# A state-space chunk in three plan steps and a router in two, with a new order of steps

**Profiler page.** One profiled execution on the slowest core, in us unless ns is written; L12 is line 12 of the kernel. 1 busy time (PEld: TensorE's weight loads), 2 busy tenths in 40 slices (PEclk: granted clock), 3 DMA queues, 4 the chain that ended last, 5 costly groups with the idle time before them and its releaser, 6 DMA issues. The chain is left out here.

```text
span 414.4 us, 4823 instructions
## 1 busy us (share of the span) xinstructions
PE 326.2 (79%) x1734; PEld 164.0 (40%) x1734; DVE 285.6 (69%) x587; ACT 159.3 (38%) x227; POOL 77.1 (19%) x73
## 2 busy tenths in 40 slices
PE   4899999968788879544578459864889979899992
PEld 2535545645554434100223334422335544344440
DVE  1958898866556653699997797999585736445334
ACT  1325554361352356723242814532243362522220
POOL 5420003330200000019930003452200000000000
PEclk9968999996789899665588665585599999999998
DMA  7930000111020000000000000000000000000001
GB/s 257 426 138 2 2 2 2 52 14 13 2 22 5 0 1 0 0 0 0 2 1 0 0 2 2 0 0 2 0 0 1 2 2 0 0 0 2 0 1 51
DMA packets 12616, 10.39 MB, mean 25 GB/s; under 512 B 8880, under 2 KB 11056, under 8 KB 12464
## 3 DMA queue, kind: packets, MB, share of 16 engines
q1 hardware_dynamic: 12592, 10.08, 7.6%
HBM read 9.55 MB, written 0.52 MB: 24 GB/s over the span
## 5 line engine op out<-in xcount | busy, mean ns | idle before, releaser
L1205 ACT ACTIVATE silu<-psum 128x512 f32<-128x512 f32 x42 | 24.9, 596 | 80.0 <-PE psum L680 66.9
L1306 POOL TENSOR_TENSOR rstd<-var_eps,half 128x4 f32<-128x4 f32 x14 | 14.2, 1016 | 219.4 <-DVE var_eps L904 219.3
L729 PE MATMUL psum<-bc_parts,sel_b 96*128 96x512 bf16 x64 | 29.3, 570 | 24.5 <-DVE q_heads L1080 19.4
L636 PE MATMUL psum<-hidden,pack_moe 128*128 128x512 f32 x84 | 45.0, 621 | 2.1 <-DVE hidden L1013 1.1
L1033 DVE TENSOR_TENSOR hidden<-silu,psum 128x512 f32<-128x512 f32 x32 | 22.0, 686 | 34.4 <-ACT silu L1205 34.2
L864 DVE TENSOR_REDUCE neg_max<-psum 128x8 f32<-128x1024 f32 x32 | 38.2, 1219 | 7.7 <-PE psum L494 7.5
L1072 DVE TENSOR_TENSOR_SCAN k_heads<-decay,k_heads 128x1024 f32<-128x1024 f32 x16 | 38.0, 2372 | 1.5 <-ACT decay L1253 1.0
L672 PE MATMUL psum<-x_t,pack_moe 128*128 128x512 f32 x64 | 35.2, 633 | 2.6 <-DVE k_heads L1067 1.2
L1253 ACT ACTIVATE decay<-att_t,neg_a 128x508 f32<-128x508 f32 x32 | 21.1, 711 | 19.5 <-DVE k_heads L1072 19.4
L636 PEld LDWEIGHTS psum<-hidden,pack_moe 128*128 128x128 f32 x84 | 16.2, 198 | 23.8 <-issue 16.5
L729 PEld LDWEIGHTS psum<-bc_parts,sel_b 96*128 96x128 bf16 x64 | 5.9, 120 | 45.0 <-DVE q_heads L1080 28.1
(11 more groups left out here) (191 smaller groups left out, 607.0 us busy)
## 6 DMA issues: line engine op xcount, KB each, us to landing
pack_moe<-in_pack_moe SPq DMA_DIRECT2D x1, 3076.0 KB, 17.4
ctx_sb<-in_ctx_t SPq DMA_DIRECT2D x2, 512.0 KB, 9.1
pack_moe<-in_pack_moe SPq DMA_DIRECT2D x1, 968.0 KB, 10.1
rows_sb<-in_rows SPq DMA_DIRECT2D x1, 896.0 KB, 7.1
x_tok<-in_x SPq DMA_DIRECT2D x2, 256.0 KB, 3.5
decay<-in_ik_row SPq DMA_DIRECT2D x1, 512.0 KB, 8.2
v_space<-in_taps_row SPq DMA_DIRECT2D x1, 512.0 KB, 4.5
v_heads_x<-in_v_ctx SPq DMA_DIRECT2D x8, 64.0 KB, 2.8
```

The lines of the kernel that those rows point to most:

```text
L636: mm(slot[3], w[:, k * 128:(k + 1) * 128], hidden[n % 3][:, :], start=k == 0, stop=k == blocks - 1).then_inc(hidden_used, 1)
L729: last = mm(dst[:, i, :], sel32_b[0:96, row:row + 1].broadcast_to([96, 128]), bc_parts[g][:, :], start=True, stop=True)
L1205: sc.activation(silu[n % 2][:, :], slot[4 + k % 2][:, 0, :], ACT.Silu).then_inc(silu_ready, 1)
```

**Timings so far.**

- Median of 3 runs: 418.33 us (418.12 to 418.72)
- Profiled execution, own time: 416.21 us
- Its span: 414.4 us
- Mean granted TensorE clock: 0.841
- TensorE busy: 326.2 us, 79%
- VectorE busy: 285.6 us, 69%
- ScalarE busy: 159.3 us, 38%
- GpSimd busy: 77.1 us, 19%

**Computes.**

```python
x = _layernorm(x + self_attention(x))                      # 1, 16 heads
x = _layernorm(x + cross_attention(ctx, x))                # 2, 8 heads
x = _layernorm(x + _L0_ffn_ref(x, ...))                    # 3, 2 shared and 16 routed experts, top 2
x = _layernorm(x + _L1_attn_ref(x, ...))                   # 4, state space
x = _layernorm(x + masked_attention(ctx, x))               # 5, 8 heads
x = _layernorm(x + _L1_ffn_ref(x, ...))                    # 6, 8 experts, top 2

# 4: the selective scan; 128 channels d, 16 states n, 128 positions l
dA = exp(einsum('bdl,dn->lbdn', delta, A))
dBu = einsum('bdl,bnl,bdl->lbdn', delta, Bm, u)
h = dA_t * h + dBu_t ; y_t = einsum('bdn,bn->bd', h, C_t)

# 3 and 6: the router
probs = softmax(x @ wg.T); topk_w, topk_idx = top_k(probs, 2)
expert_w = sum(one_hot(topk_idx) * (topk_w / sum(topk_w)))
# 6: every expert is computed for every token and weighted by expert_w
out = einsum('te,teh->th', expert_w, einsum('tei,ehi->teh', silu(h1) * h3, w2))
```

**Change tried.** The state-space chunk was one plan step; it becomes three: drive (`b`, with the B rows and the decays), scan (`n`) and read-out (`c`, with the C rows and GpSimd's additions). The semaphore `bc_used` becomes `b_used` and `c_used`. VectorE's router is cut where it waits for ScalarE's exponential, into `route` and `gates`. The second experts (layer 6) are computed densely, as before. PLAN is written anew over its whole length; the code below shows it from the last part of layer 2 on. In the earlier part, steps of layers 1 and 2 of both groups are in another order, and `delta_weights`, `taps`, `tables` and `keys` of layer 5 stand at other places.

```diff
         decay_ready, scanned, starts_ready = sem("decay_ready"), sem("scanned"), sem("starts_ready")
-        bc_used, y_sum_ready, y_ready = sem("bc_used"), sem("y_sum_ready"), sem("y_ready")
+        b_used, c_used = sem("b_used"), sem("c_used")
+        y_sum_ready, y_ready = sem("y_sum_ready"), sem("y_ready")
         vector_step, scalar_step, pool_step = sem("vector_step"), sem("scalar_step"), sem("pool_step")
         stored = sem("stored")
 
...
         def steps_of(layer, g):
 
-            if layer in MOE:
-                return [("block", layer, g, k) for k in range(MOE[layer][1])]
-            return [("chunk", layer, g, c) for c in range(CHUNKS)]
+            return [("block", layer, g, k) for k in range(MOE[layer][1])]
 
         def item(names, layer, g):
 
             def named(name):
                 if name.isdigit():
                     return steps_of(layer, g)[int(name)]
+                if layer == 4 and name[1:].isdigit():
+                    return {"b": "drive", "n": "scan", "c": "read"}[name[0]], layer, g, int(name[1:])
                 if name[1:2].isdigit():
                     b = int(name[1])
                     return {"s": ("scores", layer, g, 2 * b + (name[2:] == "b")), "m": ("maxima_t", layer, g, b),
@@ -292,43 +293,46 @@
...
-        PLAN += item("norm", 2, 1) + item("2", 3, 0) + item("route", 3, 1) + item("3 4 finish", 3, 0)
-        PLAN += item("gate_rows", 3, 1) + item("project", 3, 0) + item("0", 3, 1) + item("norm", 3, 0)
-        PLAN += item("1", 3, 1) + item("mamba_in", 4, 0) + item("2", 3, 1) + item("mamba_dt mamba_ln", 4, 0)
-        PLAN += item("3 4", 3, 1) + item("0 1 2 3 4 5", 4, 0) + item("project finish", 3, 1)
-        PLAN += item("6 mamba_z", 4, 0) + item("norm", 3, 1) + item("7 finish", 4, 0) + item("mamba_in", 4, 1)
-        PLAN += item("project", 4, 0) + item("mamba_dt", 4, 1) + item("norm", 4, 0) + item("prepare", 5, 0)
-        PLAN += item("mamba_ln", 4, 1) + item("s0a s0b s1a s1b m0", 5, 0) + item("0", 4, 1)
-        PLAN += item("m1 e0a e0b", 5, 0) + item("1", 4, 1) + item("w0 e1a", 5, 0) + item("2", 4, 1)
-        PLAN += item("e1b t0", 5, 0) + item("3", 4, 1) + item("w1 t1", 5, 0) + item("keys", 5, 1)
-        PLAN += item("project", 5, 0) + item("4", 4, 1) + item("norm", 5, 0) + item("mamba_z 5", 4, 1)
-        PLAN += item("route", 6, 0) + item("6", 4, 1) + item("gate_rows 0 1", 6, 0) + item("7", 4, 1)
-        PLAN += item("2", 6, 0) + item("finish", 4, 1) + item("3 4", 6, 0) + item("project", 4, 1)
-        PLAN += item("5", 6, 0) + item("norm", 4, 1) + item("6", 6, 0) + item("prepare", 5, 1)
-        PLAN += item("7", 6, 0) + item("s0a s0b s1a", 5, 1) + item("8", 6, 0) + item("m0", 5, 1)
-        PLAN += item("9", 6, 0) + item("s1b e0a e0b m1 e1a w0 e1b t0", 5, 1) + item("10", 6, 0)
-        PLAN += item("w1", 5, 1) + item("11", 6, 0) + item("t1 project", 5, 1) + item("12", 6, 0)
-        PLAN += item("norm", 5, 1) + item("13", 6, 0) + item("route", 6, 1) + item("14 15", 6, 0)
-        PLAN += item("gate_rows", 6, 1) + item("finish", 6, 0) + item("0 1 2 3 4 5 6", 6, 1)
-        PLAN += item("project", 6, 0) + item("7 8 9 10 11 12 13 14 15 finish project", 6, 1)
-        PLAN += item("norm", 6, 0) + item("norm", 6, 1)
...
+        PLAN += item("project", 2, 1) + item("2 3", 3, 0) + item("norm", 2, 1) + item("4 finish project", 3, 0)
+        PLAN += item("route", 3, 1) + item("norm", 3, 0) + item("mamba_in", 4, 0)
+        PLAN += item("gates gate_rows 0", 3, 1) + item("mamba_dt mamba_ln", 4, 0) + item("1 2", 3, 1)
+        PLAN += item("b0 n0", 4, 0) + item("3 4", 3, 1) + item("b1", 4, 0) + item("project", 3, 1)
+        PLAN += item("c0 n1", 4, 0) + item("finish", 3, 1) + item("c1 b2 n2 c2 b3", 4, 0) + item("norm", 3, 1)
+        PLAN += item("n3 c3 b4 n4", 4, 0) + item("mamba_in", 4, 1)
+        PLAN += item("c4 b5 n5 c5 b6 n6 mamba_z b7 c6 n7 c7 finish", 4, 0) + item("mamba_dt mamba_ln", 4, 1)
+        PLAN += item("project", 4, 0) + item("b0 mamba_z", 4, 1) + item("norm", 4, 0) + item("prepare", 5, 0)
+        PLAN += item("n0 c0", 4, 1) + item("s0a s0b s1a m0", 5, 0) + item("b1", 4, 1) + item("s1b e0a", 5, 0)
+        PLAN += item("n1", 4, 1) + item("e0b", 5, 0) + item("b2", 4, 1) + item("m1", 5, 0) + item("c1", 4, 1)
+        PLAN += item("w0", 5, 0) + item("n2", 4, 1) + item("e1a", 5, 0) + item("c2 b3 n3", 4, 1)
+        PLAN += item("e1b w1 t0", 5, 0) + item("b4", 4, 1) + item("t1 project", 5, 0) + item("c3", 4, 1)
+        PLAN += item("norm", 5, 0) + item("n4", 4, 1) + item("route gates", 6, 0) + item("b5", 4, 1)
+        PLAN += item("gate_rows", 6, 0) + item("c4", 4, 1) + item("0", 6, 0) + item("n5", 4, 1)
+        PLAN += item("1", 6, 0) + item("b6 c5 n6", 4, 1) + item("2", 6, 0) + item("c6 b7 n7", 4, 1)
+        PLAN += item("3 4", 6, 0) + item("c7 finish", 4, 1) + item("5", 6, 0) + item("project", 4, 1)
+        PLAN += item("6", 6, 0) + item("norm", 4, 1) + item("7", 6, 0) + item("prepare", 5, 1)
+        PLAN += item("8", 6, 0) + item("s0a s0b s1a", 5, 1) + item("9", 6, 0)
+        PLAN += item("m0 s1b e0a m1 e0b e1a w0 e1b t0", 5, 1) + item("10", 6, 0) + item("w1", 5, 1)
+        PLAN += item("11", 6, 0) + item("t1 project", 5, 1) + item("12", 6, 0) + item("norm", 5, 1)
+        PLAN += item("13", 6, 0) + item("route gates", 6, 1) + item("14 15", 6, 0) + item("gate_rows 0", 6, 1)
+        PLAN += item("finish", 6, 0) + item("1 2", 6, 1) + item("project", 6, 0)
+        PLAN += item("3 4 5 6 7 8 9 10 11 12", 6, 1) + item("norm", 6, 0)
+        PLAN += item("13 14 15 finish project norm", 6, 1)
...
-            def chunk(g, c):
+            def spread(g, c, s, first_row, used):
+
+                dst = claim(s, ("spread", g, c, s), used, g * CHUNKS + c + 1)
+                for i in range(NS):
+                    row = first_row + c * NS + i
+                    last = mm(dst[:, i, :], sel32_b[0:96, row:row + 1].broadcast_to([96, 128]), bc_parts[g][:, :],
+                              start=True, stop=True)
+                last.then_inc(full[s], 1)
+
+            def drive(g, c):
                 if c == 0:
                     pe.wait_ge(bc_parts_ready, g + 1)
-                for kind in range(2):
-                    unit, s = 2 * c + kind, 4 + kind
-                    dst = claim(s, ("bc", g, unit), bc_used, g * NSTATE + unit + 1)
-                    for i in range(NS):
-                        row = kind * NSTATE + c * NS + i
-                        last = mm(dst[:, i, :], sel32_b[0:96, row:row + 1].broadcast_to([96, 128]), bc_parts[g][:, :],
-                                  start=True, stop=True)
-                    last.then_inc(full[s], 1)
+                spread(g, c, 4, 0, b_used)
+
+            def read_out(g, c):
+                spread(g, c, 5, NSTATE, c_used)
...
                                      .broadcast_to([128, 2, G, experts]), ALU.is_equal))
                 then(v.tensor_tensor(picked[:, 0, :, 0:experts], picked[:, 0, :, 0:experts],
                                      picked[:, 1, :, 0:experts], ALU.add))
-                dve.wait_ge(gate_exp_ready, m)
+
+            def gates_of(layer, g):
+
+                experts = MOE[layer][0]
+                lg = logits[:, :, 0:experts]
+                full_shape = [128, G, experts]
+                dve.wait_ge(gate_exp_ready, route_rank(layer, g))
...
-            def chunk(g, c):
+            def drive_scan(g, c):
                 n = g * CHUNKS + c
                 if c:
                     dve.wait_ge(scanned, n)
-                dve.wait_ge(full[4], nth["bc", g, 2 * c])
+                dve.wait_ge(full[4], nth["spread", g, c, 4])
                 v.tensor_tensor(drive[g], slot[4], delta_u[g].unsqueeze(1).broadcast_to([128, NS, T]), ALU.mult
-                                ).then_inc(bc_used, 1)
-                dve.wait_ge(bc_used, 2 * n + 1)
-
+                                ).then_inc(b_used, 1)
+
+            def scan(g, c):
+                n = g * CHUNKS + c
+                if c:
+                    dve.wait_ge(c_used, n)
+                dve.wait_ge(b_used, n + 1)
                 dve.wait_ge(decay_ready, n + 1)
                 v.tensor_tensor_scan(state[g].rearrange("p n l -> p (n l)"),
                                      decay[c % 2][:, :, :].rearrange("p n l -> p (n l)"),
                                      drive[g].rearrange("p n l -> p (n l)"), 0.0,
                                      ALU.mult, ALU.add).then_inc(scanned, 1)
-                dve.wait_ge(scanned, n + 1)
+
+            def read_out(g, c):
+                dve.wait_ge(scanned, g * CHUNKS + c + 1)
                 if c >= 2:
                     dve.wait_ge(y_sum_ready, g * (CHUNKS - 1) + c - 1)
-                dve.wait_ge(full[5], nth["bc", g, 2 * c + 1])
-                v.tensor_tensor(read[g][c % 2], slot[5], state[g], ALU.mult).then_inc(bc_used, 1)
+                dve.wait_ge(full[5], nth["spread", g, c, 5])
```

(64 more changed lines are left out.)

**Predicted.** VectorE was taken to bound the state-space stretch and TensorE the end, so only waits and tail work could be recovered. 418.3 - 8 - 2.6 - 1 + 2.6 = 409.3 us; predicted 409.5 us, range 401 to 418 us.

**Effect.** The edit saved 2.8% of the run time.

The new kernel takes 405.04 us (median of 4 runs, 404.41 to 408.46) against 418.23 us for the kernel before on the same chip: a ratio of 0.972, 95% interval 0.964 to 0.979. The profiled execution took 405.1 us, its span is 403.3 us, against 416.21 and 414.4 us before. So the two traces differ by 11.1 us, and the medians by 13.2 us.

A forecast was written before the change was run, and what follows sets the result against it.

The forecast's parts named there:

- Who bounds the kernel: Whole kernel: VectorE limits the state-space stretch, busy 19.73 of 20 us from 180 us; TensorE the end, 20.00 of 20.
- Two named waits, of which 8 of 13.3 us were to come back: VectorE in the middle: 7.4 us behind a silu and 5.9 us for spread rows; 8 of these 13.3 us come back.
- The tail, 2.6 us for one block: Six instead of five layer 6 blocks before the second group's state-space projection take 2.6 us out of the saturated tail.
- The split router, 1 us: Splitting the router may save about 1 us more, given as an estimate.
- Two more function loads at 2.6 us: ScalarE alternates decays and silus more finely; two more function switches are charged, a loss of 2.6 us.
- The order of layers 1 and 2, nothing: The new order of the steps of layers 1 and 2 was counted as zero.

**Why the prediction was right in direction, and where it was wrong.**

**The main cause.** The kernel gained 13.2 us because the plan was put in a new order from group 0's state-space projection on: with that part put back into the old order, and the new order kept ahead of it, the kernel took 416.3 us (ratio to before 0.998). By equal work done, the traces, which differ by 11.1 us, place 7.2 us where group 1's state space runs beside attention 5 and the first expert blocks (78.8 to 71.6 us), and 2.7 us in the tail, which has one expert block less (100.54 to 97.85 us). Seven traces agree on the first of these: 71.6 to 73.3 us in the four with the new order there, 78.1 to 79.1 us in the three with the old one. The rest of the order helps it: the old order up to group 1's time-step work, with the new one behind it, gave 1.4% of the 2.8%.

**What the split is for.** The split of the chunk permits the new order and is worth nothing alone: with the drive moved ahead in the old order the kernel took 417.5 us beside 416.1 us, while the new order with scan and read-out side by side took 434.3 us, and with whole chunks 443.9 us. Scan and read-out together keep a PSUM slot filled for as long as the scan takes, and an expert block that needs it stops TensorE for 4.0 us; such waits came to 8.6 us with the two side by side and to 1.9 us in the new kernel.

**What is open in the 7.2 us.** VectorE idles 4.4 us less there and is busy 2.75 us less. TensorE does not idle less (18.8 against 19.1 us); its matmuls took 52.5 instead of 60.0 us, at a granted clock of 0.74 instead of 0.66. VectorE's waits end when matmuls and the silus behind them end, so the higher clock can be a cause of its shorter waits as well as a consequence of the order, and no run separates the two. The clock alone does not set the length: with group 1's input late this stretch took 72.7 us at 0.79, and with the routers joined 71.6 us at 0.76. The prediction had no term for the clock.

**Who bounds the kernel.** The prediction had VectorE bounding the state-space stretch and TensorE the end. That held: VectorE was busy 19.67 us of the 20 from 180 us on, TensorE 20.00 us of the 20 from 360 us on.

**Two named waits, of which 8 of 13.3 us were to come back.** This step failed, and it was the largest term of the sum. VectorE's wait for a silu at the input of group 0's state space grew from 7.4 to 8.4 us, since ScalarE still does Gelu, a function load and silu in order, and group 1's gates ahead of it took VectorE only 2 us; the waits for spread rows went from 5.9 to 3.4 us, but 1.5 us came up at the read-out. The total stayed at 13.3 us. The prediction took the largest waits of one profile for the ones that the new order would remove. What it removed was spread over many: in the middle stretch 4.4 us of idle time, among it 2.3 us behind silus and 1.9 us behind spread rows (2.5 us at the drive went, 0.6 us at the read-out came), and 2.75 us of busy time, which a prediction that let the change recover waits alone had left out. That its 409.5 us came within 4.5 us of the measured 405.0 us is in good part luck.

**Where that busy time went.** Five VectorE operations of the middle stretch took 6.7 us before and 3.6 us after, at the same sizes: one scan 3.12 against 2.28 us, the sum of attention 5 1.30 against 0.69, a shift 0.92 against 0.19, a comparison 0.79 against 0.23 and the variance offset 0.58 against 0.17 us. Before, four of the five ran beside a GpSimd addition and the last beside a GpSimd TENSOR_SCALAR. Before, VectorE and GpSimd:

```profile
263.09 3.12 DVE L1072 TENSOR_TENSOR_SCAN k_heads<-decay,k_heads 128x1024 f32<-128x1024 f32 x1
268.13 1.30 DVE L936 TENSOR_TENSOR h_tok<-att,x_tok 128x512 f32<-128x512 f32 x1
```

```profile
262.80 1.27 POOL L1319 TENSOR_TENSOR x_res<-x_res,h_tok 128x512 f32<-128x512 f32 x1
...
267.62 1.26 POOL L1316 TENSOR_TENSOR h_tok<-q_heads 128x512 f32<-128x512 f32 x1 [3.55 <-DVE q_heads L1080]
```

After, the same two operations:

```profile
262.12 0.69 DVE L947 TENSOR_TENSOR h_tok<-att,x_tok 128x512 f32<-128x512 f32 x1
268.69 2.28 DVE L1093 TENSOR_TENSOR_SCAN k_heads<-decay,k_heads 128x1024 f32<-128x1024 f32 x1
```

The overlap did not go away with the new order; its cost moved. Before, the addition at 262.80 us was already running when the scan began, and the scan took 3.12 us and the addition 1.27 us. In the new kernel a scan started first, and it took 2.29 us and the addition 3.25 us:

```profile
252.43 2.29 DVE L1093 TENSOR_TENSOR_SCAN k_heads<-decay,k_heads 128x1024 f32<-128x1024 f32 x1
```

```profile
252.54 3.25 POOL L1345 TENSOR_TENSOR h_tok<-q_heads 128x512 f32<-128x512 f32 x1 [12.64 <-DVE q_heads L1103]
```

Four additions took 3.1 to 3.3 us in this stretch of the new kernel and none did before, which is most of GpSimd's rise from 19.2 to 25.5 us. GpSimd was busy for only a third of the stretch and so had time for it; one wait of VectorE for GpSimd is new, 1.2 us behind the last scan of group 0. In each of these pairs the one that started second was the slow one; that the overlap is the reason is read from the traces alone, and no run isolated it.

**The tail, 2.6 us for one block.** Right: 100.54 to 97.85 us is 2.7 us.

**The split router, 1 us.** Too small. With all four routers joined the kernel took 408.1 us against 405.0 us, and in its trace the Gelu of the state-space input came 3.0 us later, so the split is worth about 3 us. Neither trace shows a wait of VectorE for the exponential; the split lets the norm that opens the state space start 2.5 us earlier.

**Two more function loads at 2.6 us.** The count was right and the charge wrong. ScalarE has two function loads more (28 against 26) and is busy 2.6 us longer (161.9 against 159.3 us), but VectorE's waits for decays fell from 1.0 to 0.6 us and its waits for silus in the stretch from 5.7 to 3.4 us, so no wait shows the two loads on the path. The page "ScalarE: Activation LUTs" of the Trainium skill, section "What ACT_TABLE_LOAD costs", puts the load at about 1283 ns and a drain of about 1380 ns beside it. The traces show the 1.28 us; here the next activation starts as the load ends (a load from 167.00 to 168.28 us, the decay at 168.29 us), so the drain is not seen.

**The order of layers 1 and 2, nothing.** It fits what could be measured: with the old order there the Gelu of group 0's state space started within 0.2 us of the new kernel's. Only two runs stand behind this (407.2 and 410.2 us), and a difference of a few us stays open. Early input of group 1, which the prediction did not price, is worth 2.6 us by the trace: with it late, the sum behind group 1's state space stood at 308.1 instead of 305.5 us. Counted from the last norm ahead of the move it is 3.7 us.

**The parts do not add up.** The first part of the new order alone gave nothing, the back part alone 1.4%, both together 2.8%. In the back part alone, group 1's second convolution started only at 235.9 us, behind VectorE's time-step work, and at 228.7 us, beside it, in the new kernel; that this is the missing half is not shown.

**What to carry to other kernels.**

In a plan of in-order steps, ask of each step how long it keeps a shared buffer filled while another engine works, not only how long it runs; splitting it there pays only together with an order that puts other work into the gap, and such an order may be far worse than the old one without the split. A long single wait in the profile need not be the first to go: compare stretches cut at equal work done before saying where a gain will come from. Cutting a step where it hands over to another engine paid here because it let the next stage's opening step pass. Where two engines slow each other, ask which of them starts first and which has idle time to lose.

**What the runs showed of the hardware.**

With TensorE busy for 19 us of 20 in both, the new kernel was granted full clock from 320 to 340 us, and the kernel with group 1's input late, which has nearly the same steps there, a mean of 0.74 between the two levels of 1.2 and 2.4 GHz. The tail then took 102 instead of 98 us, and runs of that kernel lay 5.7 us apart (408.3 to 414.0 us). Stretches cut at equal work done show a shift of 2.6 us that such medians hide, but they carry the clock of their own execution too: the kernel before and the one with only the drive moved ahead have the same order up to group 0's third norm, and stood 3.9 us apart there (147.40 and 143.46 us), with granted clocks of 0.83 and 1.00 from 80 to 100 us.

In the middle stretch the granted clock was 0.66 before and 0.74 in the new kernel, where TensorE's matmuls took 52.5 instead of 60.0 us. The page "TensorE: Matmul & The Clock Gate" of the Trainium skill, section "Loop structure matters more than you think", says that the loop nest decides whether matmuls stay warm. This case agrees in so far as the order of the plan went with the clock: 0.73 to 0.79 in the four traces with the new order there, 0.62 to 0.66 in the three with the old one. Less idle time does not explain it, as TensorE was idle for 18.8 us of this stretch before and for 19.1 us after.

GpSimd additions of 128x512 took 1.27 us in most places and 3.1 to 3.3 us when they started beside a running scan of VectorE; a scan of 128x1024 that started beside a running addition took 3.12 instead of 2.28 us.
